# One minus z of a GRU step formed on GpSimd in place of VectorE

**Profile.** How to read it: one execution, slowest core, us unless ns; L and a number is a source line. 1 busy time by engine, 2 the same in 40 slices (tenths; PEclk the granted TensorE clock), 3 DMA queues, 4 the chain that set the end, 5 groups by cost and what they waited for, 6 DMA issues and landing times.

```text
span 5142.0 us, 94291 instructions
## 1 busy us (share of the span) xinstructions
PE 4066.0 (79%) x23748; PEld 2535.8 (49%) x23748; DVE 3951.1 (77%) x16438; ACT 2261.2 (44%) x5431; POOL 3118.2 (61%) x3410
## 2 busy tenths in 40 slices
PE   5666666507888888888888888888888888989887
PEld 4444444203555555555555555555555555555555
DVE  4566666698897979697979797978798888878732
ACT  3333333313454545454444444454545444545444
POOL 0011111136777777777777777777777777777773
PEclk8655555659999999999999999999999999999998
DMA  1000000202333333333333333233323233323331
GB/s 47 1 0 0 0 0 0 57 25 73 89 88 84 87 87 88 88 84 92 84 87 84 91 84 90 81 90 85 90 81 94 80 91 83 91 81 91 86 93 32
DMA packets 157924, 354.71 MB, mean 69 GB/s; under 512 B 71716, under 2 KB 75812, under 8 KB 156968
## 3 DMA queue, kind: packets, MB, share of 16 engines
q0 software_dynamic: 96912, 200.34, 15.4%
q1 hardware_dynamic: 60440, 148.01, 9.4%
HBM read 345.49 MB, written 4.61 MB: 68 GB/s over the span
## 4 chain that ended last, share of the span: by engine, by line
DVE 38%; PE 19%; issue 13%; POOL 5%; DMA 2%; ACT 2%; DVEq 1%; POOLq 0%; ACTq 0%
PE ps L955 19%; DVE w L1562 5%; DVE topi L1379 5%; POOL rows L943 5%; DVE top L1373 4%; DVE miss L1504 3%; DVE sc L1385 3%; DVE away L1533 2%; DVE miss L1509 2%; DMA rows<-table_dram,idxT 2%; DVE sm L1572 2%; DVE cs L1385 1%; DVE idxf L1538 1%; DVE fin L1373 1%; DVE left L1343 1%
## 5 line engine op out<-in xcount | busy, mean ns | idle before, releaser
L943 POOL DMA_INDIRECT rows<-table_dram,idxT x3024 | 3030.9, 1002 | 1021.2 <-issue 795.2
L955 PE MATMUL ps<-w,dtab 128*128 128x375 f32 x4096 | 1525.6, 496 | 0.0
L1562 DVE SCALAR_TENSOR_TENSOR w<-ps,ex 128x750 f32<-128x750 f32 x1024 | 954.9, 932 | 651.7 <-PE ps L955 587.7
L955 PEld LDWEIGHTS ps<-w,dtab 128*128 128x128 f32 x4096 | 782.1, 198 | 358.4 <-issue 53.2
L1231 ACT ACTIVATE ex<-ps 128x750 f32<-128x750 f32 x1024 | 817.0, 798 | 306.9 <-PE ps L955 291.2
L955 PE MATMUL ps<-rank_dense,half 128*128 128x375 bf16 x1920 | 473.7, 329 | 294.1 <-DVE w L1562 291.1
L955 PE MATMUL ps<-parts,half 128*128 128x375 bf16 x2176 | 552.5, 336 | 69.1 <-ACT ex L1231 44.7
L473 POOL COPY states<-n_h 64x32 f32 (+1 forms) x375 | 76.1, 203 | 848.0 <-DVE n_h L462 848.0
L955 PEld LDWEIGHTS ps<-rank_dense,half 128*128 128x128 bf16 x1920 | 152.3, 98 | 747.9 <-DVE w L1562 569.8
L366 PE MATMUL ps<-h_moving,early 128*64 128x32 f32 x2250 | 317.6, 297 | 241.7 <-DVE h_moving L459 241.7
L366 PEld LDWEIGHTS ps<-h_moving,early 128*64 128x64 f32 x2250 | 267.7, 219 | 433.4 <-DVE h_moving L459 433.3
(11 more groups left out here) (216 smaller groups left out, 6479.2 us busy)
## 6 DMA issues: line engine op xcount, KB each, us to landing
dtab<-dense_dram SPq DMA_DIRECT2D x256, 512.0 KB
rows<-table_dram,idxT POOLq DMA_INDIRECT x3024
xin<-x_dram SPq DMA_DIRECT2D x16, 187.5 KB
half<-halves_dram POOLq DMA_DIRECT2D x1, 1920.0 KB, 14.2
early<-early_dram SPq DMA_DIRECT2D x1, 1800.5 KB, 9.1
rows_in<-hh SPq DMA_DIRECT2D x16, 93.8 KB, 2.2
rows_in<-uu SPq DMA_DIRECT2D x16, 93.8 KB, 2.2
u_front<-rows_in SPq DMA_DIRECT2D x16, 93.8 KB, 2.4
```

The lines of the kernel that those rows point to most:

```text
L943: nc.gpsimd.indirect_dma_start(out=rows[:, place * GROUP + j, :], out_offset=None, in_=table[:, :], in_offset=bass.IndirectOffsetOnAxis(ap ...
L955: return nc.tensor.matmul(out_, lhsT, rhs, start=start, stop=stop, skip_group_check=open_bank)
L1562: nc.vector.scalar_tensor_tensor(w[:, p % 2, :, :], ps[:, 2:4, 0:T], float(K), ex[:, p % 2, :, :], ALU.is_lt, ALU.mult).then_inc(s_w, 1)
```

**Timings so far.**

| what | value |
|---|---|
| median of 3 runs | 5139.3 us (5137.6 to 5143.58) |
| profiled execution, its own time | 5143.85 us |
| its span in the trace | 5142.0 us |
| busy: TensorE, VectorE, ScalarE, GpSimd | 79%, 77%, 44%, 61% of the span |
| 130 to 900 us (nearly all GRU): VectorE busy | 482.90 us of 770.00 |
| 130 to 900 us: GpSimd busy | 73.50 us of 770.00 |

**Task.**

```python
def step(h, xt):
    gh = h @ w_hh.T + b_hh
    r = sigmoid(xt[:, :H] + gh[:, :H])
    z = sigmoid(xt[:, H:2 * H] + gh[:, H:2 * H])
    n = tanh(xt[:, 2 * H:] + r * gh[:, 2 * H:])
    h_new = (1.0 - z) * n + z * h
    return h_new, h_new
```

**Change tried.** VectorE no longer forms one minus z. GpSimd does, at the head of its step: it waits for z, counts a semaphore up, and runs the same instruction on the same tiles; VectorE waits for the result as before.

```diff
@@ VectorE, step
                 dve.wait_ge(s_zs, s + 1)
-                nc.vector.tensor_scalar(keep[:, k, 1::2], z[:, k, :], -1.0, 1.0, ALU.mult, ALU.add).then_inc(s_omz, 1)
                 dve.wait_ge(s_st, s + 1)
                 nc.vector.tensor_tensor(mixed[:, k, 1::2], z[:, k, :], after[:, 1 - k, 1::2], ALU.mult).then_inc(s_zh, 1)
                 dve.wait_ge(s_omz, s + 1)
@@ GpSimd, step
                 k = (q * LEN + j) % 2
+                pool.wait_ge(s_zs, s + 1)
+                pool.sem_inc(s_passed, 1)
+                nc.gpsimd.tensor_scalar(keep[:, k, 1::2], z[:, k, :], -1.0, 1.0, ALU.mult, ALU.add).then_inc(s_omz, 1)
                 pool.wait_ge(s_st, s + 2)
                 pool.sem_inc(s_passed, 1)
                 nc.gpsimd.tensor_copy(states[:, bass.ds(s, 1), :].rearrange("p o b -> p (o b)"), after[:, k, 1::2]).then_inc(s_kept, 1)
```

**Outcome.** Change in run time: +0.35%.

| | kernel before | changed kernel |
|---|---|---|
| median | 5139.3 us (5136.98 to 5144.84, 9 runs) | 5159.35 us (5154.45 to 5162.64, 9 runs) |
| ratio | | 1.0035, 95% interval 1.0025 to 1.0045 |
| span of the profiled execution | 5142.0 us | 5149.7 us |

The changed kernel is slower, by 20 us between the medians and by 13 to 23 us by the interval (0.0025 and 0.0045 of 5139.3).

A forecast was written before the change was run, and what follows sets the result against it. The GRU's chain of waits was taken to set the time: the scan 0.11 to 0.15 us later, taken as 0.13 over 375 steps, adds 49 us. Forecast 5188 us, with 5158 to 5226 holding it 8 times in 10.

The forecast's parts named there:

- the GRU's chain carries the change in full: GRU, 375 steps each needing the state before: a step's chain of waits sets the time, 0.13 us a step, 49 us.
- VectorE's pair and not tanh ended the wait before: GRU step: one minus z, then z times old state, end 0.09 us before the scan; tanh ends 0.18 before.
- GpSimd starts 0.25 us after what it waits for: GpSimd's one minus z, judged by its state copy: answer 0.45 us after its input's end, 0.20 of it work.
- VectorE sees the answer after 0.05 to 0.09 us: From GpSimd's answer to the scan: 0.05 to 0.09 us, so the scan starts 0.11 to 0.15 us later than before.
- The way to a faster kernel: GpSimd starts 0.10 us after z, ends within 0.20; scan up to 0.05 us sooner, about 19 us, 5120 us; chance 0.09.

**Why the prediction got the direction right and the size wrong.**

**The main cause.** The changed kernel took 5159.35 us against 5139.3 (ratio 1.0035, 1.0025 to 1.0045): 20 us more, where 49 and 5188 us had been forecast. It is slower because the scan that makes each step's new state now waits for GpSimd: 374 of its 375 instances do by the trace, for 83.0 us in all. One minus z leaves GpSimd 0.40 us after z's end (0.19 until it starts, 0.21 to run) and the scan starts 0.04 later, 0.44 in all. With VectorE's own pair the scan started 0.39 us after z's end (502.10 to 502.49). The GRU's steps went from 1.975 to 2.015 us, 15.0 us over 374 of them. With GpSimd forming one minus z as well, but VectorE's used, the kernel was as fast as before (1.0005, 0.9996 to 1.0014). With GpSimd's instruction doubled, each step was longer by 0.179 us, the 0.18 between its two starts. So it is the wait, and not contention.

**That the GRU's chain carries the change in full: right.** In all four experiments the change of the GRU's length and that of the kernel's time agreed within 2 us, from -16 to +82 us. For the changed kernel itself the GRU's 15.0 us lie within the 13 to 23 us of the ratio's interval.

**That VectorE's pair and not tanh ended the wait before: right, but with less to gain than 0.09 us a step.** The prediction put VectorE's product 0.09 us before the scan and tanh 0.18. With one minus z formed by nobody, a constant in its place, the step took 1.932 us against 1.975 and the kernel 17 us less (0.9968, 0.9955 to 0.998). There the product and tanh end together, and the scan starts 0.13 us behind them. Of the 0.18 behind tanh, 0.05 was thus to be had. The 0.13 could be read before: in the GRU's first steps TensorE's granted clock was 0.85 (180 to 188 us, nearer to 2.4 GHz, the upper of its two levels; 0.50, the lower one of 1.2 GHz, from 190 us on), tanh started 0.31 us after z's start (187.74 to 188.05) and not 0.17 as later, and it was the last to end. Here is the third step of the kernel before, in the timeline:

```profile
187.74 0.19 ACT L409 ACTIVATE z<-ps 64x32 f32<-64x32 f32 x1
...
188.05 0.23 ACT L411 ACTIVATE n_zh<-n_before_tanh 64x32 f32<-64x32 f32 x1
188.06 0.18 DVE L454 TENSOR_TENSOR n_zh<-z,n_h 64x32 f32<-64x32 f32 x1
188.41 0.22 DVE L458 TENSOR_TENSOR_SCAN h_moving<-zero_one_minus_z,n_zh 64x32 f32<-64x32 f32 x1 [0.17 <-ACT n_zh L411]
```

Tanh ends at 188.28 and the scan starts at 188.41. The same step of the changed kernel:

```profile
187.26 0.23 ACT L411 ACTIVATE n_zh<-n_before_tanh 64x32 f32<-64x32 f32 x1
187.33 0.21 POOL L472 TENSOR_SCALAR zero_one_minus_z<-z 64x32 f32<-64x32 f32 x1 [0.23 <-ACT z L409]
187.62 0.22 DVE L457 TENSOR_TENSOR_SCAN h_moving<-zero_one_minus_z,n_zh 64x32 f32<-64x32 f32 x1 [0.26 <-POOL zero_one_minus_z L472]
```

There too it is 0.13 from tanh's end (187.49), and from the scan of the second step to this one it took 1.74 us in both kernels (186.67 to 188.41; 185.88 to 187.62): where tanh holds the scan, the change costs nothing. The view names GpSimd as the releaser, whose end at 187.54 is the latest; but from there the scan needs 0.04 us in the later steps, and here it starts after 0.08. So GpSimd had 0.04 us to spare. That was shown by making GpSimd later: its instruction doubled cost these steps 0.14 us (1.88) and not 0.18, and one more semaphore increment 0.04 (1.78) and not 0.08.

**That GpSimd starts 0.25 us after what it waits for: the step that failed.** The prediction took GpSimd's answer as 0.45 us from z's end, from its copy of the state, which starts 0.25 us after its input and takes 0.20. It measured 0.19 and 0.21. The prediction said that the copy's start might hold address work that one minus z is spared, and left it in the sum. The trace of the kernel before bears that doubt out: in the last 15 steps, which stand outside the loop with a fixed address, the copy starts 0.17 us after its input (910.25 to 910.42 below). The timeline of the kernel before, one of those steps:

```profile
909.97 0.28 DVE L462 TENSOR_TENSOR_SCAN n_h<-zero_one_minus_z,n_zh 64x64 f32<-64x64 f32 x1
...
910.42 0.20 POOL L473 COPY states<-n_h 64x32 f32<-64x32 f32 x1 [1.77 <-DVE n_h L462]
```

and GpSimd's sequencer has a register instruction for the 360 copies of the loop and none for these 15 (the view of the copy's line, kernel before; ns min/median/max):

```profile
L473 POOLq FUSED_REGOPS  x360: 46/46/65, 185.8 to 894.6; - x180
```

That the address makes the whole difference of 0.08 us is argued from these rows; no run changed it alone.

**That VectorE sees the answer after 0.05 to 0.09 us: too long as well.** It took 0.04 (500.07 to 500.11). Both errors point the same way: 0.50 to 0.54 us from z's end to the scan was forecast, 0.44 measured. Against the middle of the forecast the start was 0.06 too long (22 us over 374 steps), the way back 0.03, and the work 0.01 too short. The price is the small difference between this sum and VectorE's 0.39, so being 0.08 too long on 0.52 turned 0.04 to 0.05 us a step into 0.13, and 15 us in the GRU (20 between the medians) into 49.

**The way to a faster kernel**, which the prediction gave a chance of 0.09, would have needed GpSimd to start 0.10 us after z, and it started 0.19 after. One more semaphore increment ahead of its instruction made each step 0.079 us longer (29 us over the GRU's 374 intervals), so an increment of that price may well be what separates 0.19 from 0.10. No run leaves GpSimd's own increment out, so that part stays open.

The Trainium skill, GPSIMD Engine Reference, Elementwise — side-by-side cycle accounting, keeps to VectorE for elementwise work and names two software hops of GpSimd ahead of each instruction. By that rule the changed kernel should lose, and the trace agrees: 0.44 us against 0.39. Its ratio of 1.96, which it states for a tensor_tensor add at N=2048, is not that of one minus z at 64x32: this took 212 ns on GpSimd and 175 on VectorE, a ratio of 1.21. More of the hand-off lies around the instruction: 0.19 us to the start and 0.04 back, where VectorE started its own 0.03 after z.

**What to carry to other kernels.**

To move a small instruction to an idle engine is worth only what its removal takes off the step before another input of the next instruction becomes the last (here 0.043 us of a 0.09 us slot, 16 us over the GRU), and it buys a whole hand-off: start after the input, duration, and the way back (here 0.44 us from z's end). Here the removal gained 0.043 us a step and the hand-off cost 0.083, which leaves the loss of 0.040. Since such a price is the difference of two nearly equal paths, take each term from the nearest instruction of the same kind, without address work, and look in the trace's first and last steps for instances that show a term bare.

**What had not been expected of the hardware.**

- A semaphore increment on GpSimd between its wait and its instruction costs 0.08 us (0.27 against 0.19 us from z's end to the start; 0.079 us a step), though the profile counts none of it as busy time.
- Two independent instructions on GpSimd in a row overlap: each takes 0.21 us and the second starts 0.18 after the first. On VectorE two of 0.18 start 0.09 apart.
- The copy on GpSimd, in the loop with its address in a register, starts 0.25 us after its input, and outside the loop with a fixed address 0.17, while the register instruction itself shows 46 ns.
- GpSimd's work at the same moment as VectorE's, on the same input tile, slowed neither (0.21 us on GpSimd, 0.17 and 0.18 on VectorE as apart; kernel time 1.0005 of before).
